# Router, experts and the next attention's values as one unrolled stage, batch by batch, with a reordered opening

**Trace summary.** The page is one execution under the profiler, slowest core; times in us unless marked ns, Lnnn a source line. Parts: engine busy times, 40 slices in busy tenths (PEclk is TensorE's granted clock), DMA queues, the critical chain, the costliest instruction groups (busy, mean ns, idle before and its releaser), DMA issues. The chain is left out here.

```text
span 2095.7 us, 35185 instructions
## 1 busy us (share of the span) xinstructions
PE 1773.2 (85%) x11482; PEld 1465.7 (70%) x11482; DVE 1106.8 (53%) x2699; ACT 890.1 (42%) x1885; POOL 739.5 (35%) x670
## 2 busy tenths in 40 slices
PE   4799999999995499999999997668888863299998
PEld 2678788788884378888888886435545553199998
DVE  2676677677774334444443444346666743155453
ACT  2666676667671223323332332146656631022231
POOL 2444545445543234434443442100000012445454
PEclk9899999999996599999999999579998985599999
DMA  5200000000000222223312311000000010423331
GB/s 136 103 1 2 1 2 1 1 2 2 1 2 2 78 84 84 70 90 90 91 63 91 90 60 40 0 21 3 1 1 2 0 41 22 171 73 111 98 93 21
DMA packets 86887, 96.72 MB, mean 46 GB/s; under 512 B 17695, under 2 KB 65184, under 8 KB 86688
## 3 DMA queue, kind: packets, MB, share of 16 engines
q1 hardware_dynamic: 72413, 83.26, 12.7%
q0 software_dynamic: 7296, 8.47, 2.0%
q10 hardware_dynamic: 7044, 3.43, 0.7%
HBM read 78.43 MB, written 17.47 MB: 46 GB/s over the span
## 5 line engine op out<-in xcount | busy, mean ns | idle before, releaser
L405 POOL TENSOR_TENSOR l_probs<-l_probs,l_inverses 128x512 f32<-128x512 f32 x256 | 260.7, 1040 | 296.4 <-DVE l_inverses L879 296.4
L1327 POOL TENSOR_TENSOR scaled<-gate,weight 128x512 f32<-128x512 f32 x132 | 170.8, 1294 | 328.7 <-ACT gate L1281 328.7
L1360 DVE TENSOR_TENSOR hidden<-psum,scaled 128x512 f32<-128x512 f32 x132 | 91.3, 692 | 345.7 <-POOL scaled L1327 345.7
L1281 ACT ACTIVATE gate<-psum 128x512 f32<-128x512 f32 x132 | 78.8, 597 | 380.4 <-PE psum L1227 380.4
L866 DVE TENSOR_REDUCE l_neg_max<-psum 128x2 f32<-128x1024 f32 x128 | 156.4, 1223 | 83.7 <-PE psum L565 83.2
L1227 PE MATMUL psum<-xT_hi,w_hi 128*128 128x512 f32 x528 | 165.7, 395 | 13.5 <-POOL w_lo L1334 13.4
L725 ACT ACTIVATE l_probs<-psum,l_neg_max 128x512 f32<-128x512 f32 x256 | 175.1, 698 | 0.6 <-DVE l_neg_max L866 0.6
L734 ACT CAST l_probsT_hi<-psum 128x512 fp32r<-128x512 f32 x256 | 139.3, 596 | 78.4 <-PE psum L573 78.2
L872 DVE TENSOR_TENSOR l_probsT_lo<-psum,l_probsT_hi 128x512 fp32r<-128x512 f32 x256 | 163.7, 675 | 11.4 <-ACT l_probsT_hi L734 11.3
L1240 PE MATMUL psum<-w_hi,hidden_hi 128*128 128x256 f32 x528 | 152.0, 288 | 17.2 <-DVE hidden_lo L1365 14.0
L1227 PE MATMUL psum<-xT_lo,w_hi 128*128 128x512 f32 x528 | 164.1, 392 | 0.0
(11 more groups left out here) (275 smaller groups left out, 4275.1 us busy)
## 6 DMA issues: line engine op xcount, KB each, us to landing
weight<-comb_dram SPq DMA_DIRECT2D x264, 128.0 KB, 2.9
w<-in_w SPq DMA_DIRECT2D x16, 1024.0 KB, 5.7
w_raw<-in_w_gu SPq DMA_DIRECT2D x33, 256.0 KB, 3.0
dispatched_dram<-l_UT SPq DMA_DIRECT2D x8, 650.0 KB, 6.4
rows<-dispatched_dram SPq DMA_DIRECT2D x8, 650.0 KB, 8.7
w_raw<-in_w_d SPq DMA_DIRECT2D x33, 128.0 KB, 3.1
x<-in_hidden SPq DMA_DIRECT2D x4, 512.0 KB, 11.0
l_w_o<-in_w_o ACTq DMA_DIRECT2D x1, 2048.0 KB, 16.3
```

Source lines behind the costliest of these rows:

```text
L405: pool.tensor_tensor(probs[:, q, :], probs[:, q, :], inverses[:, k % 4, i:i + 1].to_broadcast([P, S]), ALU.mult).then_inc(scaled, 1)
L1327: pool.tensor_tensor(scaled[:, u, :], gate[:, u, :], weight[:, buffer, :], ALU.mult).then_inc(scaled_done, 1)
```

**Old kernel.**

| what | value |
|---|---|
| median of 3 runs | 2091.2 us |
| profiled execution, own time | 2097.46 us |
| profiled execution, span | 2095.7 us |
| mean granted clock of TensorE | 0.912 |
| busy: TensorE / VectorE / ScalarE / GpSimd | 85% / 53% / 42% / 35% |

**Task.**

```python
x = x + latent_attention(layernorm(x))        # 16 heads of 128
x = x + experts(layernorm(x))                 # below
x = x + alibi_attention(layernorm(x))         # 16 heads of 16; v = layernorm(x) @ W_v
x = x + capacity_experts(layernorm(x))        # 8 experts, top 2

# experts: 64 of width 64, top 8, and one shared expert with a sigmoid gate
logits = h @ router_w.T
top_vals, top_idx = top_k(softmax(logits), 8); top_vals /= top_vals.sum(-1)
for e in range(64):                           # every token goes through every expert
    g, u = split(h @ wgu[e].T)
    out += (silu(g) * u) @ wd[e].T * comb[:, e]     # comb is 0 where e is not chosen
out += sigmoid(h @ shared_expert_gate_w.T) * shared_expert(h)
```

**Modification.** The opening: GpSimd clears its zero rows first, ScalarE loads the table for the square root with a dummy activation, the issues of two weight loads on ScalarE's queue move behind its first two copies, the loads of batches 1 to 3 wait for the first transposes, and VectorE's clearing of operand rows moves behind its first normalisation. `WARM` is 0, so its loop issues nothing.

`experts_prepare` and `alibi_prepare` go, and `experts` holds their work, unrolled, batch by batch. Groups of 3 pairs replace the first shared pair and 8 turns of 4; the split weights have two buffers of 3 pairs each; the shared expert's sigmoid is made of an exponential, an addition and a reciprocal. Of the next attention, `experts` makes the values and loads the weights; `alibi_attention` makes the biases. The core of the diff:

```diff
                 load_x(0)
                 sp.dma_start(w_uq[:, :, :], ins["w_uq"].rearrange("(h p) k -> p h k", p=P)).then_inc(uqk_loaded, 16)
+                sp.wait_ge(side_made, 1)
...
+                pool.memset(zeros, 0.0).then_inc(zero_set, 1)
+                pool.wait_ge(zero_set, 1)
+                pool.memset(zeros.rearrange("p (r w) -> p r w", r=CT)[:, :, D:D + 1], NOWHERE).then_inc(zero_set, 1)
...
                 for to, of in small:
                     act.dma_start(to, of).then_inc(small_loaded, 16)
                 act.dma_start(w_uk[:, :, :], ins["w_uk"].rearrange("(h p) k -> p h k", p=P)).then_inc(uqk_loaded, 16)
-                act.dma_start(w_uv[:, :, :], ins["w_uv"].rearrange("(h p) k -> p h k", p=P)).then_inc(uvo_loaded, 16)
-                act.dma_start(w_o[:, :, :], ins["w_o"].rearrange("(h p) k -> p h k", p=P)).then_inc(uvo_loaded, 16)
...
                 act.wait_ge(consts, 2)
+                act.activation(warm[:, :], eps[:, :], ACT.Sqrt)
                 deviations(0, 1, 0)
                 act.wait_ge(small_loaded, 16 * 7)
-                for i in range(KEYBIAS):
+                for i in (TURN0, TURN1):
+                    prepare(0, i, banks[2 + i])
+                act.dma_start(w_uv[:, :, :], ins["w_uv"].rearrange("(h p) k -> p h k", p=P)).then_inc(uvo_loaded, 16)
+                act.dma_start(w_o[:, :, :], ins["w_o"].rearrange("(h p) k -> p h k", p=P)).then_inc(uvo_loaded, 16)
+                for i in range(LATENT, KEYBIAS):
                     prepare(0, i, banks[2 + i])
...
+                dve.memset(c_first[KV:SPLIT, :, :].bitcast(F32), 0.0).then_inc(c_zeroed, 1)
+                dve.wait_ge(c_zeroed, 1)
+                dve.memset(c_first[KV:KA, :, :].bitcast(F32), 1.0)
+                dve.memset(c_first[SPLIT - 1:SPLIT, :, :].bitcast(F32), 1.0)
+                dve.memset(q_low[KV:SPLIT, :, :].bitcast(F32), 0.0).then_inc(filled, 1)
...
-def experts_prepare(nc, x, ident, eps, banks, xT_hi, xT_lo, comb_dram, ins):
...
+def experts(nc, x, ident, eps, psum, banks, comb_dram, xT1, v_all, w_out1, w_qk, lo_rows, ins):
+        PR = 3
+        TURNS = (E0 // 2 + 1) // PR
+        GROUP = PR * B
+        UNITS = TURNS * GROUP
...
+        w_hi, w_lo = sb("w_hi", [P, 2, PR, GU + D], F32R), sb("w_lo", [P, 2, PR, GU + D], F32R)
...
+                def load_weight(n):
+                    g, b, p = place(n)
+                    if n >= 4:
+                        sp.wait_ge(scaled_done, n - 3)
                     for i in range(2):
+                        row = 2 * (g * PR + p) + i
+                        sp.dma_start(weight[i * I0:(i + 1) * I0, n % 4, :],
+                                     comb_dram[row:row + 1, tokens(b)].to_broadcast([I0, S])) \
+                            .then_inc(weight_loaded[n % 4], 16)
+                sp.dma_start(w_r[:, :, :], ins["w_router"].rearrange("(c p) k -> p c k", p=P)).then_inc(router_loaded, 16)
+                for s in range(PR):
+                    load_weights(s)
+                sp.dma_start(w_v[:, :, :], ins["w_v"].rearrange("(c p) k -> p c k", p=P)).then_inc(values_loaded, 16)
+                sp.dma_start(w_out1[:, :, :], ins["w_out1"].rearrange("(c p) k -> p c k", p=P)).then_inc(out_loaded, 16)
+                sp.dma_start(w_qk[:, :, :, :, :], ins["w_qk"].rearrange("g a (c p) m -> p g a c m", p=P)).then_inc(out_loaded, 16)
+                sp.dma_start(lo_rows[:, :], ins["lo_rows"]).then_inc(out_loaded, 16)
+                for n in range(UNITS):
+                    g, b, p = place(n)
+                    if g == 0 and p == 0:
+                        sp.wait_ge(combT_done, b + 1)
+                        sp.dma_start(comb_dram[:, tokens(b)], combT[:, b % 2, :]).then_inc(stored, 16)
+                        sp.wait_ge(stored, 16 * (b + 1))
+                    load_weight(n)
+                    s = g * PR + n % GROUP
+                    if n % GROUP < PR and g + 1 < TURNS:
+                        sp.wait_ge(w_split, s + 1)
+                        load_weights(s + PR)
+                sp.wait_ge(out_loaded, 48)
...
+                def gates_ups(n):
+                    g, b, p = place(n)
+                    u = n % 2
+                    if g == 0 and b == 0:
+                        pe.wait_ge(w_split, p + 1)
+                    elif b == 0:
+                        pe.wait_ge(w_split, g * PR + p + 1)
+                    if g == 0 and p == 0:
+                        pe.wait_ge(xT_lo_done, b + 1)
+                    if n >= 2:
+                        pe.wait_ge(hidden_done, n - 1)
                     parts = ((w_hi, xT_hi), (w_hi, xT_lo), (w_lo, xT_hi))
...
+                def down(n):
+                    g, b, p = place(n)
+                    pe.wait_ge(lo_done, n + 1)
+                    if p == 0 and n >= 2 * PR:
+                        pe.wait_ge(added, n // PR - 1)
+                    if p == 0 and g == 0 and b < 2:
+                        pe.wait_ge(combT_done, 1 if b == 0 else B)
...
+                turn(0)
+                route(0)
+                turn(1)
+                route(1)
+                turn(2)
+                route(2)
+                for n in range(UNITS):
+                    gates_ups(n)
+                    if n == 0:
+                        turn(3)
+                        turn_comb(0)
+                        route(3)
+                    if n in (1, 3, 4):
+                        turn_comb((1, 3, 4).index(n) + 1)
+                    if n >= 2:
+                        down(n - 2)
+                down(UNITS - 2)
+                down(UNITS - 1)
+                turn_again(0)
+                turn_again(1)
+                values(0)
+                turn_again(2)
+                values(1)
+                turn_again(3)
+                values(2)
+                values(3)
...
+                def split(s):
+
+                    g, p = divmod(s, PR)
+                    act.wait_ge(w_loaded[p], 32 * (g + 1))
+                    if g >= 2:
+                        act.wait_ge(down_done, (g - 2) * GROUP + (B - 1) * PR + p + 1)
+                    act.copy(w_hi[:, g % 2, p, :], w_raw[:, p, :]).then_inc(w_hi_done, 1)
+
...
+                act.activation(warm[:, :], eps[:, :], ACT.Sqrt)
+                root(0, 0, 1)
+                copy_turned(0)
+                root(0, 1, B)
+                split(0)
+                copy_turned(1)
+                exps(0)
+                copy_turned(2)
+                split(1)
+                exps(1)
+                copy_comb(0)
+                copy_turned(3)
+                split(2)
+                for n in range(UNITS):
+                    g, k = divmod(n, GROUP)
+                    silu(n)
+                    if n > 0:
+                        high(n - 1)
+                    if n == 2:
+                        exps(2)
+                        exps(3)
+                    if n in (1, 3, 4):
+                        copy_comb((1, 3, 4).index(n) + 1)
+                    if g + 1 < TURNS and k in (5, 7, 9):
+                        split((g + 1) * PR + (k - 5) // 2)
+                high(UNITS - 1)
+                root(1, 0, 2)
+                root(1, 2, B)
                 for b in range(B):
+                    copy_again(b)
...
+                def normalise_again(b):
+                    pool.wait_ge(rstd3_done, b // 2 + 1)
+                    for t in batch_tiles(b):
+                        pool.tensor_scalar(xn[:, t, :], x[:, t, :], meanvar[:, 1, t, 0:1], rstd[:, 1, t:t + 1],
+                                           ALU.subtract, ALU.mult).then_inc(xn3_pool, 1)
+
+                high_x(0)
+                low_x(0)
+                split(0)
+                high_x(1)
+                low_x(1)
+                split(1)
+                split(2)
+                high_x(2)
+                low_x(2)
+                high_x(3)
+                low_x(3)
+                for n in range(UNITS):
+                    g, k = divmod(n, GROUP)
+                    scale(n)
+                    if g + 1 < TURNS and k in (5, 7, 9):
+                        split((g + 1) * PR + (k - 5) // 2)
+                normalise_again(1)
+                normalise_again(3)
...
+                statistics(0, 0, stats_done, meanvar_done)
+                invert(0, 0, 1, 1)
+                dve.wait_ge(rstd_done, 1)
+                normalise(0)
+                for b in range(1, B):
+                    statistics(0, b, stats_done, meanvar_done)
+                invert(0, 1, B, 2)
+                dve.wait_ge(rstd_done, 2)
+                normalise(1)
+                take_logits(0)
+                choose(0)
+                normalise(2)
+                weigh(0)
+                take_logits(1)
+                choose(1)
+                normalise(3)
+                weigh(1)
+                take_logits(2)
+                take_logits(3)
+                for n in range(UNITS):
+                    hide(n)
+                    if n > 0:
```

(243 more changed lines are left out.)

318 lines of the change are left out of this document (152 added, 166 removed).

**Estimate beforehand.** TensorE was taken to bound the middle only while expert units run. Terms of 23, 15, 552, 5, 19 and 10 us made 624 against about 731, gaining 107; with 7 from the opening, 1977 us, range 1955 to 2005.

**Outcome.** New time over old: 0.9619, so faster.

| what | before | after |
|---|---|---|
| median (4 runs each) | 2089.78 us | 2012.29 us |
| lowest to highest | 2085.65 to 2096.91 | 2008.99 to 2015.51 |
| profiled execution, own time | 2097.46 us | 2009.18 us |
| profiled execution, span | 2095.7 us | 2007.5 us |
| mean granted clock of TensorE | 0.912 | 0.934 |

The changed kernel takes 0.9619 of the time before, 95% interval 0.9594 to 0.9643: 77.5 us less.

A forecast was written before the change was run, and what follows sets the result against it.

The forecast's parts named there:

- opening gains: Kernel's opening: ScalarE's table load stood behind two DMA issues, which move behind two copies; a gain of 3 to 11, taken as 7 us.
- first statistics to first unit: Ahead of the expert units: only batch 0 precedes the first unit, weights already loaded and split; first unit 23 us after 645.
- extra time of the first five units: First expert units: 15 us of waits, since the first combination weights go through memory before a third unit may start.
- 132 units: Expert units: all 132 are kept, each 4.18 us with no wait on TensorE, 552 us that the change can't shorten.
- last unit's chain: End of the expert units: 5 us for the chain of the last unit.
- last sum to the last values: End of the expert stage: statistics, GpSimd's normalising, turn, copy and product hang on the last sum, 19 us.
- barrier and biases, to the attention's first query: Before the next attention's scores: 10 us for the barrier and the biases, which now precede them on VectorE.
- the ways to lose: Unrolled units each wait 1 us longer, on GpSimd's scaling and splits or instructions: 132 us, ending at 2109 us; slower 0.02.

**Why the prediction was wrong: the direction and the places held, the units' period did not.**

The kernel became 77.5 us faster, 2089.78 to 2012.29 us. The prediction was 1977 us, range 1955 to 2005, a gain of 114: right in its direction and its places, over 7 us outside its range. The main cause of the gain is that the chains ahead of and behind the expert units (one unit is one pair of experts for one batch) became shorter. Between the profiled executions, first statistics to first unit fell from 74.4 to 24.2 us, and last unit's start to the attention's first score from 91.4 to 54.1. Of these last 37 us, 32 were gained up to the last values and 5 between them and the first score; the traces show the places, and no run took the causes there apart. Term by term, as the prediction summed it:

| step of the prediction | predicted, us | measured, us |
|---|---|---|
| opening gains | 7 | 9.3 |
| first statistics to first unit | 23 | 24.2 |
| extra time of the first five units | 15 | 14.0 |
| 132 units | 552 | 572 |
| last unit's chain | 5 | 5.2 |
| last sum to the last values | 19 | 26.8 |
| barrier and biases, to the attention's first query | 10 | 10.9 |

Without the opening, the measured terms add up to 653 us where the prediction had 624, a gain of 78 us in place of 107; with the opening it is 88, as the profiled spans show. That is 26 of the 35 us by which the forecast was off. The other 9 lie between profiled executions and medians: the prediction took times read in an execution of 2097.46 us off a median of 2091.2, and the profiled execution of the changed kernel was 3.1 us below its own median.

- **The step that failed is the 552 us for the units.** The prediction took the shortest period of before, 4.18 us, for all 132 of them. But before, 2 units in every 16 took 5.15 us, which is 4.30 on average and 568 us for 132. Afterwards 3 in every 12 take 4.69 and the others 4.23, 4.34 on average while weights are split; with the 30 waits there are, 132 units take 572 us. So groups of 3 pairs and a second buffer for the split weights took hardly any waiting out of the units: behind the first five units 15 waits of 0.97 us became 30 of 0.46, 14.6 us in all became 13.8.
- **The cause of those waits is shown.** While GpSimd subtracts to make a pair's low weights (1.85 us), VectorE's subtraction for the hidden values takes 1.71 us in place of 0.68, and TensorE's narrow matmuls need its result. With GpSimd's subtraction moved to VectorE, all 132 of the hidden values' subtractions took under 0.7 us and the kernel 1997.93 us, 14.4 us less. The prediction had named GpSimd's scaling and splits among the ways to lose, at 1 us in every unit; it was 0.46 in 30 of 132, from the splits, and it was in the trace of before already, where VectorE's subtraction took up to 2.18 us beside a split.
- The other 6 us of this term, 4.18 to 4.23 us for a unit without a wait, lie for the most part in the twelve wide matmuls: from the first one's start to the last one's start they take 2.56 us, before 2.52. The cause stays open; no run tried it.
- **The second miss is the end of the stage**, 26.8 us for 19. ScalarE takes its work in order, and its copies of the first transposed batches stood behind a square root that waited 7.60 us for the last batch's statistics. With two copies moved ahead of it this stretch took 21.3 us and the kernel 2005.52 us, 6.8 us less. Of the 5.5 us in the stretch, 3.1 are the earlier start of the first value matmuls; 2.5 are the clock: sixteen of them took 6.13 us at a granted clock of 0.60, behind the wait, and 3.62 us at 1.00 without it.
- **The front was sized right, but what carries it is the chain, not the overlap.** The prediction spoke of batch 0 alone preceding the first unit. With all four batches prepared before the first unit, the kernel took 2016.74 us, and from first statistics to the last unit's start 613.7 us against 605.7 with the overlap and 643.9 before the change. Of 38.2 us gained there, 30.2 need no overlap: they belong to operations on whole batches in place of a ring of single tiles, weights loaded and split meanwhile, and no barrier, which no run took apart.
- The opening held: with the old one put back the expert stage began at 646.9 us, with the new one at 633.7 to 638.7 in four kernels. So it gave 8 to 13 us, where the prediction took 7 out of a range of 3 to 11.

**What to carry to other kernels.**

Take a loop's cost from its average over whole rounds, waits included, not from a stretch of the timeline that happens to be smooth: 0.12 us in each of 132 units was 16 us here. Before a second buffer is credited with anything, ask which wait it removes: here the wait came from one engine's instruction that held up another's, and moving the work between the engines removed it (14.4 us), while with the new groups and the second buffer the waits summed to nearly the same (13.8 us for 14.6). In a stage that ends in a chain, put an in-order engine's early work ahead of whatever waits for the last data.

**What the runs showed of the hardware.**

A VectorE subtraction of two operands from on-chip memory (SBUF) was held up by a GpSimd subtraction that ran beside it. In the changed kernel one started at 909.76 us, while GpSimd's ran from 909.07 to 910.92, and ended at 911.47, 0.55 us after GpSimd's. So did all 30 such meetings in this trace and all 23 in the trace of before, whether VectorE's had started 0.21 or 0.69 us after GpSimd's: VectorE's took 1.68 to 2.18 us in place of 0.68, GpSimd's 1.82 to 1.86 throughout. The Trainium skill (SBUF — State Buffer, Who interferes with whom) says that a VectorE instruction with two inputs in SBUF and a GpSimd instruction that reads SBUF exclude one another, and the second waits until the first has finished. The trace agrees with it but for 0.13 us: what is left behind GpSimd's end is 0.55 us and not the whole 0.68.

The same subtraction of 128x768 values took 0.95 us on VectorE and 1.85 us on GpSimd. The sixteen position biases took VectorE 7.81 us in the changed kernel and 5.45 us before, where GpSimd did nothing meanwhile. The longer ones are those beside GpSimd's work: the first took 2.00 us, beside GpSimd's clearing of 1.81 us, and ended 0.28 us after it; four took 0.61 us beside its copies of the value rows; the other eleven took 0.41 us, before 0.42.

Four kernels with the same attention stage, one execution of each, came to the end of it up to 5 us apart (first statistics of the experts at 633.7 to 638.7 us), so a difference of a few us is read from a stage and not from one run's total.
